# One ring for dBx and h, a packed split of C, and scans two units ahead

## What was changed

dBx and h no longer have buffers of four slots each: GpSimd writes dBx into a ring of 12 slots and the scan writes h over it in place. The credit of the scans is 9 instead of 4, so GpSimd may be up to eight units ahead of the scans. VectorE issues the scan of unit i+2 before the product of unit i, where it was i+1. GpSimd multiplies 6 units with C instead of 7, and at set places (POOL_AT); VectorE multiplies 10 instead of 9, and the units 1, 2 and 9, 10 that follow TensorE's longer pieces of work are GpSimd's. TensorE takes GpSimd's products into y at set, later places (TOTAL_AT), and y of a tile is added after the second unit of the next one, except for the last tile of a step. The buffers of the softplus are gone; it works in the dt and u slots of other tiles. The split of C works on all 128 partitions with 196 columns each instead of 96 with 784, with two tensor_tensor operations in place of two scalar_tensor_tensor; its three parts go out to DRAM and come back in the layout that TensorE reads. The transfers of the split are issued by ScalarE, those of the broadcast rows stay on SyncE. The diff, in the order constants, buffers, SyncE, GpSimd, ScalarE, VectorE, TensorE; most removed lines are left out, as they stand in the listing above:

```diff
...
 BSLOTS = 4
-POOLED = (1, 3, 4, 7, 9, 10, 12)
+HSLOTS = 12
+AHEAD = 9
+POOLED = (1, 2, 5, 9, 10, 12)
+POOL_AT = (6, 7, 9, 13, 14, 15)
+ROW_AT = (3, 4, 6, 10, 11, 13)
+TOTAL_AT = (6, 7, 11, 13, 14, 15)
+CSLOTS = 3
+PACK = 32 * T // 128
 DIRECT = tuple(i for i in range(N) if i not in POOLED)
...
-        dBx, at = cut(0, 128, [UB, T])
...
+        hb, at = cut(0, 128, [HSLOTS, T])
         prod, at = cut(at, 128, [2, T])
...
         b_sb, at = cut(at, 128, [BSLOTS, T])
...
+        split, at = cut(at, 128, [3, PACK], BF16)
...
-        credits = [(h_ready, UB), (pprod_ready, NP), (dbx_ready, BSLOTS), (mean_mixed, 3)]
-        credits += [(s, 2) for s in (prod_used, pprod_used, ln1_turned, xn_ready, padded, silu_done, norm_scaled,
+        credits = [(h_ready, AHEAD), (pprod_ready, CSLOTS), (pprod_used, CSLOTS), (dbx_ready, BSLOTS), (mean_mixed, 3)]
+        credits += [(s, 2) for s in (prod_used, ln1_turned, xn_ready, padded, silu_done, norm_scaled,
                                      att_out, q_in, q_fc2_half)]
...
+                def tile(step, par, t, last):
                     g = step * TILES + t
                     for i in range(N):
                         sp.wait_ge(dbx_ready, g * N + (i + 1))
                         apart(sp)
                         spread_row(b_sb[:, i % BSLOTS, :], bc_dram[par, 0], t, last, i, b_spread[i % BSLOTS])
...
+                        if i in ROW_AT:
+                            at = ROW_AT.index(i)
+                            sp.wait_ge(pprod_ready, g * NP + (at + 1))
                             apart(sp)
...
+                def step_body(k, c):
                     step = p * STEPS + k * NT + c
+                    sp.wait_ge(b_stored, step * 16 + 17)
+                    apart(sp)
...
+                        tile(step, c % 2, t, True)
...
+                        step_body(k, c)
...
+                    pool.tensor_tensor(hb[:, (t * N + i) % HSLOTS, :], u[:, t, :], b_sb[:, j, :],
+                                       ALU.mult).then_inc(dbx_ready, 1)
+                def times_c(g, t, at):
+                    i, j = POOLED[at], at % CSLOTS
+                    pool.wait_ge(c_spread[j], g * 64 + (at // CSLOTS + 1) * 32)
+                    pool.wait_ge(h_ready, g * N + (i + 1 + AHEAD))
+                    pool.wait_ge(pprod_used, g * NP + (at + 1))
+                    pool.tensor_tensor(pprod[:, j, :], hb[:, (t * N + i) % HSLOTS, :], c_sb[:, j, :],
                                        ALU.mult).then_inc(pprod_ready, 1)
...
                         for i in range(N):
                             direct(g, t, i)
...
+                            if i in POOL_AT:
+                                times_c(g, t, POOL_AT.index(i))
                             if i == 13:
...
+                    mag, ex = dt[:, (t + 1) % TILES, :], u[:, (t + 1) % TILES, :]
                     if part == 0:
...
+                        act.activation(halves(mag), two(c_bank), ACT.Abs, bias=bias).then_inc(sp_act, 1)
+                        act.activation(halves(dt[:, t, :]), two(c_bank), ACT.Relu, bias=bias).then_inc(prep_free, 1)
                     if part == 1:
...
+                        act.activation(ex, mag, ACT.Exp, scale=-1.0).then_inc(sp_act, 1)
                     if part == 2:
...
+                        act.activation(mag, ex, ACT.Copy, bias=1.0).then_inc(sp_act, 1)
+                        act.activation(u[:, t, :], ex, ACT.Ln, bias=1.0).then_inc(sp_act, 1)
...
+                def store_rows(step, par):
+                    act.wait_ge(low_ready, step + 1)
+                    apart(act)
+                    act.dma_start(bc_dram[par].rearrange("w s n t -> (w s n) t"), lowrank[0:4 * N, :]).then_inc(b_stored, 16)
+                def load_packed(step, par):
+                    act.wait_ge(b_stored, step * 16 + 17)
+                    apart(act)
+                    act.dma_start(c_pk, bc_dram[par, 1].rearrange("s n (q x) -> (s n q) x", q=4)).then_inc(c_packed, 16)
                 def split_act_part(part, step):
                     if part == 0:
...
+                        act.wait_ge(c_packed, step * 16 + 16)
+                    else:
                         act.wait_ge(split_dve, step * 2 + 1)
...
+                    act.activation(split[:, part, :], c_pk, ACT.Copy).then_inc(split_act, 1)
+                def store_split(step):
+                    act.wait_ge(split_dve, step * 2 + 2)
+                    apart(act)
+                    act.dma_start(c3_dram.rearrange("r p x -> p r x"), split).then_inc(c3_stored, 16)
+                def load_split(step, par):
+                    act.wait_ge(c3_stored, step * 16 + 16)
+                    apart(act)
+                    act.dma_start(slot(bc, par), c3_dram.rearrange("r (m q) x -> (r m) (q x)", q=4)).then_inc(bc_loaded, 16)
                 def decay(g, k, t, i):
                     if i == 0:
...
-                    act.wait_ge(h_ready, g * N + (i + UB - 1))
+                    act.wait_ge(h_ready, g * N + (i + AHEAD - 1))
                     act.activation(dA[i % 2], dt[:, t, :], ACT.Exp,
                                    scale=negA[:, k * UPS + t * N + i:k * UPS + t * N + i + 1]).then_inc(dA_ready, 1)
...
                             if nxt:
                                 keep(g, t, i - 2, kept)
...
+                            if following and i in (4, 5, 6):
+                                softplus_act(i - 4, *following)
                             if nxt and t == 1 and i == 12:
                                 low_act(step + 1)
...
+                            if nxt and t == 1 and i == 14:
+                                store_rows(step + 1, (c + 1) % 2)
+                            if nxt and t == 2 and i == 2:
+                                load_packed(step + 1, (c + 1) % 2)
+                            if nxt and t == 2 and i == 3:
+                                split_act_part(0, step + 1)
+                            if nxt and t == 2 and i == 7:
+                                split_act_part(1, step + 1)
+                            if nxt and t == 2 and i == 11:
+                                store_split(step + 1)
+                            if nxt and t == 2 and i == 14:
+                                load_split(step + 1, (c + 1) % 2)
...
+                store_rows(p * STEPS, 0)
...
+                load_packed(p * STEPS, 0)
...
                     split_act_part(part, p * STEPS)
+                store_split(p * STEPS)
+                load_split(p * STEPS, 0)
                 for i in range(2):
...
+                    mag, ex, total = dt[:, (t + 1) % TILES, :], u[:, (t + 1) % TILES, :], dt[:, t, :]
                     if part == 0:
                         dve.wait_ge(sp_act, g * 4 + 4)
...
+                        dve.scalar_tensor_tensor(mag, mag, -1.0, ex, ALU.add, ALU.subtract).then_inc(sp_dve, 1)
                     if part == 1:
...
+                        dve.tensor_tensor(total, u[:, t, :], total, ALU.add).then_inc(sp_dve, 1)
                     if part == 2:
                         dve.wait_ge(sp_dve, g * 2 + 2)
...
+                        dve.tensor_tensor(total, total, mag, ALU.subtract).then_inc(dt_ready, 1)
+                def split_dve_part(part, step):
                     dve.wait_ge(split_act, step * 2 + (part + 1))
...
+                    dve.tensor_tensor(split[:, 2, :] if part else c_pk, c_pk, split[:, part, :],
+                                      ALU.subtract).then_inc(split_dve, 1)
                 def scan(g, t, i):
...
-                    before = (i - UB) % N
+                    n, here = g * N + i, hb[:, (t * N + i) % HSLOTS, :]
                     dve.wait_ge(dA_ready, n + 1)
                     dve.wait_ge(dbx_ready, n + 1 + BSLOTS)
-                    if before in POOLED:
-                        dve.wait_ge(pprod_ready, g * NP + POOLED.index(before) + 1 + (NP if i >= UB else 0))
-                    dve.tensor_tensor_scan(hst[:, i % UB, :], dA[i % 2], dBx[:, i % BSLOTS, :],
...
+                def times_c(g, t, i):
                     if i in POOLED:
                         return
                     at = DIRECT.index(i)
...
+                    dve.wait_ge(h_ready, g * N + (i + 1 + AHEAD))
                     dve.wait_ge(c_ready, g * ND + (at + 1))
...
+                    dve.wait_ge(prod_used, g * ND + (at + 1))
+                    dve.tensor_tensor(halves(prod[:, at % 2, :]), halves(hb[:, (t * N + i) % HSLOTS, :]), two(c_bank),
                                       ALU.mult).then_inc(prod_ready, 1)
...
                     dve.wait_ge(prod_used, g * ND + (ND + 2))
...
+                    dve.wait_ge(pprod_used, g * NP + (NP + CSLOTS))
...
                         after = t + 1 if t < TILES - 1 else 0 if nxt else None
...
+                        for i in range(N):
+                            if i + 2 < N:
+                                scan(g, t, i + 2)
                             elif after is not None:
...
```

(122 more changed lines are left out.)

93 lines of the change are left out of this document (11 added, 82 removed).

## What the kernel has to compute

```python
dts = softplus(einsum('bkrl,kdr->bkdl', dts, dt_proj_w) + dt_proj_b)
A = -exp(A_logs)
def step(h, inp):                       # x, dt per channel; B, C per state
    xt, dtt, Bt, Ct = inp
    h = h * exp(dtt[..., None] * A) + (dtt * xt)[..., None] * Bt[:, :, None, :]
    return (h, einsum('bkdn,bkn->bkd', h, Ct))
```

## Baseline

| what | value |
|---|---|
| time, median of 3 (lowest to highest) | 12391.49 us (12389.45 to 12400.7) |
| profiled execution: its time, its span | 12299.27 us, 12297.5 us |
| busy, share of the span: VectorE | 9660.2 us, 79% |
| GpSimd | 9048.2 us, 74% |
| TensorE matmuls | 8248.0 us, 67% |
| ScalarE | 4799.4 us, 39% |
| mean granted TensorE clock | 0.831 |

### Profiler output for the unedited kernel

The page is one execution under the profiler, slowest core; times in us unless marked ns, Lnnn a source line. Parts: engine busy times, 40 slices in busy tenths (PEclk is TensorE's granted clock), DMA queues, the critical chain, the costliest instruction groups (busy, mean ns, idle before and its releaser), DMA issues.

```text
span 12297.5 us, 131506 instructions
## 1 busy us (share of the span) xinstructions
PE 8248.0 (67%) x24508; PEld 4346.1 (35%) x24508; DVE 9660.2 (79%) x7926; ACT 4799.4 (39%) x8142; POOL 9048.2 (74%) x4788
## 2 busy tenths in 40 slices
PE   5677667766667666666666666677666667666666
PEld 2333333334333333333433333333343333333334
DVE  6888888855788888886478888888647888888854
ACT  2444444442344444444234444444423444444442
POOL 3999899941489899984139989998414998999941
PEclk9888888886788888888678888888867888888876
DMA  3666666640366666654036666666403666666630
GB/s 98 193 192 184 182 195 188 184 108 6 97 184 188 180 189 190 185 181 111 5 94 190 188 181 188 185 185 184 111 5 94 189 187 181 188 190 192 185 92 8
DMA packets 754965, 1861.74 MB, mean 151 GB/s; under 512 B 176631, under 2 KB 177976, under 8 KB 753668
## 3 DMA queue, kind: packets, MB, share of 16 engines
q1 hardware_dynamic: 754532, 1857.39, 51.1%
HBM read 1824.88 MB, written 32.11 MB: 151 GB/s over the span
## 4 chain that ended last, share of the span: by engine, by line
issue 30%; POOL 22%; DVE 17%; PE 13%; DMA 9%; SPq 4%; ACT 2%; POOLq 1%; DVEq 1%; ACTq 0%
POOL arena L496 15%; DMA arena<-bc_scratch 9%; DVE arena L872 9%; POOL arena L505 6%; PE ps L1278 3%; PE ps L1185 3%; SPq L403 3%; DVE arena L883 2%; PE ps L1307 2%; DVE xconv L837 2%; PE ps L1270 1%; POOL arena L488 1%; ACT ps L616 1%; POOL arena L474 1%; PE ps L1128 1%
## 5 line engine op out<-in xcount | busy, mean ns | idle before, releaser
L872 DVE TENSOR_TENSOR_SCAN arena<-ps,carry,arena 128x784 f32<-128x784 f32 x3072 | 5579.3, 1837 | 759.5 <-POOL arena L496 635.2
L496 POOL TENSOR_TENSOR arena<-arena 128x784 f32<-128x784 f32 x3072 | 5893.7, 1944 | 209.1 <-DVE arena L872 156.6
L1185 PE MATMUL ps<-arena,ident 128*128 128x392 f32 x12288 | 5150.6, 567 | 0.0
L616 ACT ACTIVATE ps<-arena,negA 128x784 f32<-128x784 f32 x3072 | 2814.5, 916 | 5127.1 <-DVE arena L872 5127.1
L1185 PEld LDWEIGHTS ps<-arena,ident 128*128 128x128 f32 x12288 | 2706.2, 223 | 1874.9 <-issue 835.6
L505 POOL TENSOR_TENSOR arena<-arena 128x784 f32<-128x784 f32 x1344 | 2669.7, 1986 | 582.6 <-PE ps L1185 519.9
L1177 PE MATMUL ps<-arena,sel 96*128 (+1 forms) x3456 | 949.5, 359 | 2500.6 <-DVE arena L883 2405.3
L883 DVE TENSOR_TENSOR arena<-arena,ps 128x784 f32<-128x784 f32 x1728 | 1640.6, 949 | 530.6 <-PE ps L1177 419.8
L474 POOL TENSOR_TENSOR arena<-arena,neg_half 112x4 f32<-112x4 f32 (+1 forms) x176 | 204.8, 1180 | 1879.5 <-DVE arena L991 1693.0
L1177 PEld LDWEIGHTS ps<-arena,sel 96*128 96x128 bf16 x3456 | 265.9, 100 | 3412.7 <-DVE arena L883 2619.3
L488 POOL TENSOR_TENSOR arena<-arena,xconv 128x784 f32<-128x784 f32 x192 | 394.0, 2052 | 557.4 <-DVE arena L852 557.4
(11 more groups left out here) (142 smaller groups left out, 6325.1 us busy)
## 6 DMA issues: line engine op xcount, KB each, us to landing
arena<-bc_scratch SPq DMA_DIRECT2D x2944, 392.0 KB
arena<-bc_scratch SPq DMA_DIRECT2D x2944, 196.0 KB
arena<-bc_scratch SPq DMA_DIRECT2D x192, 98.0 KB, 3.8
bc_scratch<-arena SPq DMA_DIRECT2D x64, 196.0 KB, 3.4
xconv<-in_x SPq DMA_DIRECT2D x8, 1176.0 KB, 14.8
xn_scratch<-arena SPq DMA_DIRECT2D x4, 2352.0 KB, 10.6
arena<-xn_scratch SPq DMA_DIRECT2D x4, 2352.0 KB, 13.7
arena<-in_x SPq DMA_DIRECT2D x4, 2352.0 KB, 24.9
```

The lines of the kernel that those rows point to most:

```text
L496: pool.tensor_tensor(dBx[:, j, :], u[:, t, :], b_sb[:, j, :], ALU.mult).then_inc(dbx_ready, 1)
L616: act.activation(dA[i % 2], dt[:, t, :], ACT.Exp, scale=negA[:, k * UPS + t * N + i:k * UPS + t * N + i + 1]).then_inc(dA_ready, 1)
L872: dve.tensor_tensor_scan(hst[:, i % UB, :], dA[i % 2], dBx[:, i % BSLOTS, :], carry[:, t * N + i:t * N + i + 1], ALU.mult, ALU.add).then_i ...
L1185: mm = pe.matmul(ps[:, y_bank + h, 0:RCH], ident[:], buf[:, h * RCH:(h + 1) * RCH], start=False, stop=False, skip_group_check=True)
```

## A guess before measuring

VectorE and GpSimd share the limit at 50.1 us a group; afterwards GpSimd's 44.6 us plus about 1.9 us of waits gives 46.5, saving 3.6 us in each of 192 groups, 690 us: 11,700 us, range 11,480 to 11,980.

## Measured

Slower: a run takes 8.2% more time than it did.

The kernel after takes 13409.85 us (median of four runs, 13369.53 to 13428.51), the kernel before 12390.47 us beside it: ratio 1.0817, 95% interval 1.0791 to 1.0844, so 8% slower. On another chip, run again unchanged, the ratio was 1.0708 (1.0676 to 1.0740). The experiments ran on two chips on which the kernel before took 12,206 and 12,221 us, so they are compared by ratios. Some executions are 1.4 to 5% longer than the others of the same kernel (on the chip of the second comparison 12,388 us before and 13,378 us after, near the times of the first): the ratios of the experiments leave them out, and the traces of the moved sum, of the scan one ahead and of both edits at once are of such longer ones.

What follows compares the result with a forecast made beforehand.

Steps and rivals of the forecast that it cites:

- The ring, the three product buffers and the late sums remove the lockstep waits: Steady scan phase: GpSimd may run eight units ahead; about 1.9 us of waits a group remain.
- The addition of y leaves the path in two tiles of three: VectorE's addition of y: off the path in two tiles of three; the last y stays among the 1.9 us of waits.
- GpSimd sets the pace at 44.6 us, VectorE's floor is 42.6: Busy floors per group of 16 units, from 46.6 us for GpSimd and 43.4 for VectorE; GpSimd was to set the pace.
- The extra product: Product with C moved between engines, per group: takes 1.99 us off GpSimd and gives VectorE 0.95 us.
- The split's saving of 1.8 us a group: VectorE's two split operations, 1.78 and 4.11 us a step, shrink to an estimated 0.25 us each, 1.8 us a group less.
- The strongest way to slower: ScalarE waits in order for split transfers, holding up decays: 24 us a step, 1,540 us, ending near 13,240; chance of slower 0.06.

## Afterwards

### Why the prediction was wrong

The prediction was 11,700 us, 5.6% faster; the kernel became 8% slower. The main cause: scanning two units ahead puts each product with C, and all of TensorE's work behind it, one scan later, and the late sum of GpSimd's product of unit 5 then lies behind scan 13, where GpSimd needs the buffer. GpSimd stands, the next group's dBx comes late, and VectorE's scans wait 4.2 us for it in each of 192 groups. They had waited as long for GpSimd before, 4.0 us, but then because GpSimd was at work for 46.1 of 50.1 us; now it is at work for 42.5 of 56.5, so the work taken off it gained nothing. On top came 3.3 us a group of waiting for ScalarE's decays, 2.1 us before the addition of y and 2.9 us of VectorE's own time, less 2.0 us by which its products' waits fell.

With the scan one unit ahead again, and nothing else undone, the kernel takes 0.9846 of the time of before instead of 1.0708 to 1.0817. With the scan left two ahead and only that one sum moved, from the product of unit 11 to that of unit 7, it takes 0.9962. With both, 0.9821: the two gains are mostly one stall with two cures, not two costs.

- **"The ring, the three product buffers and the late sums remove the lockstep waits."** This is the step that failed. I counted how far each buffer lets GpSimd run ahead (eight units) and took no account of its order. GpSimd takes its work in one order: dBx of the next group stands behind its own last product, and that product waits for a sum. Its products waited 9.9 us a group instead of 2.8, and the scans still 4.2 us for dBx. The late sums were a new wait, not a relief.

- **"The addition of y leaves the path in two tiles of three."** True in its place, but there was nothing to relieve: before, y waited for nothing in the traced 2000 us. In the third tile it now waits for the last sums, 6.5 us at the end of one traced step. Over all tiles y cost 2.1 us a group of new wait.

- **"GpSimd sets the pace at 44.6 us, VectorE's floor is 42.6."** GpSimd's busy time fell from 46.1 to 42.5 us a group, 3.6 us where 2.0 were predicted. VectorE's rose to 46.2 instead of falling. The extra product cost 0.95 us as predicted. The split's saving of 1.8 us a group was not there in the first trace: the first subtraction on 196 columns took 5.54 us in the mean, where I had estimated 0.25; in a second trace of the same kernel it took 1.28. The three softplus operations rose from 4.1 to 6.0 us a group. All these operations read two operands from SBUF, and their longer ones end a fixed time after an instruction of GpSimd (0.83 us with 784 columns, 0.22 with 196), so part of VectorE's busy time is waiting for GpSimd, although busy time had been read as free of waits. Even with the stall cured VectorE is busy 912 us of 1000 in the trace of the kernel that scans one ahead, and the time stops at 0.98 of before instead of the 0.944 that was forecast. With two of the three softplus operations left out the one-ahead kernel came to 0.9385, so VectorE's time is on the path there.

- **The strongest way to slower** was that ScalarE, working in its order, holds up the decays. It does, but not for transfers: the wait for the packed C was 8.0 us in 2000. It stood 129.6 us for TensorE's projection of the next group's dt, 86.1 us for that of the next step's rows and 99.8 us behind the split's second subtraction, and the scans waited 115.7 us for decays, 3.3 us a group. By the unit at which they waited, 55.9 us of this stand behind the rows, 40.9 behind dt and 18.9 behind the split. The projection of the rows starts after the product of unit 8, which two-ahead scanning moved behind scan 10, while ScalarE's place for copying its result follows scan 10 as before; that of dt now starts after the product of unit 0, behind scan 2, and ScalarE's place for it follows scan 2 too. With the scan one ahead that wait of the scans was gone. That the time named for this case, 13,240 us, lies near the measured one is chance.

What stays open: how VectorE's time is divided between waits inside its operations and the work itself, and what the ring and its credit are worth alone, which no run separates from the rest of the change.

### What to carry to other kernels

A deeper ring helps only an engine that can reach it: follow each engine's queue in order and ask, at every instruction that needs a release, which later work of the same engine stands behind it. When a product or a scan moves by one place, everything that it releases on other engines moves with it, so the places where those engines wait must be moved too; here one number in one table was worth 7 per cent or more. And before an operation is priced by its columns, see in the trace whether its time depends on what another engine does beside it: here 196 columns took from 0.33 to 12.60 us.

### What the hardware showed

In these traces an operation of VectorE with two inputs from SBUF could last over several instructions of GpSimd. In the kernel after, the split's subtractions on 196 columns took from 0.33 to 12.60 us. The timeline of one of 10.99 us (L478 and L487 are GpSimd's multiplications, L884 the scan):

```profile
2006.16 3.69 POOL L478 TENSOR_TENSOR arena<-arena 128x784 f32<-128x784 f32 x2
...
2008.08 10.99 DVE L876 TENSOR_TENSOR arena<-arena 128x196 f32<-128x196 f32 x1
...
2009.78 1.90 POOL L487 TENSOR_TENSOR arena<-arena 128x784 f32<-128x784 f32 x1
2011.63 7.21 POOL L478 TENSOR_TENSOR arena<-arena 128x784 f32<-128x784 f32 x4
2018.99 3.58 DVE L884 TENSOR_TENSOR_SCAN arena<-ps,carry,arena 128x784 f32<-128x784 f32 x2
```

It ends at 2019.07, 0.23 us after GpSimd's run does. This is regular: from 600 to 2600 us all 66 softplus operations of the kernel after that took over 1.2 us ended 0.83 us after the end of a GpSimd instruction. It need not be the end of a run: for 14 of the 66, and with the scan one ahead for 63 of 99, GpSimd's next instruction followed within 0.1 us. Scans and products with C, which read one operand from PSUM, kept means of 1.84 and 0.95 us from 600 to 2600 us. The Trainium skill, page "SBUF — State Buffer", section "Who interferes with whom", says that a VectorE instruction with two SBUF inputs contends with a GpSimd instruction that reads SBUF, and that the pair of ports which the two share is an exclusive lock; the trace agrees, and shows besides that the wait can last over several GpSimd instructions in a row, here five after the one during which it began.
